# Softmax sums of an attention layer on TensorE: four strips of 32 PSUM rows instead of two of 64

### Which function is being tuned?

```python
q = _rope_headaxis((x @ Wq.T + bq).reshape(b, s, 16, 64)) / jnp.sqrt(64.)
k = _rope_headaxis((x @ Wk.T + bk).reshape(b, s, 16, 64))
v = (x @ Wv.T + bv).reshape(b, s, 16, 64)
...
scores = jnp.einsum('bcxhd,bcyhd->bhcxy', qc, k3)      # 256 queries, 768 keys
scores = jnp.where(valid[None, None], scores, -jnp.inf)
probs = jax.nn.softmax(scores, axis=-1)
ctx = jnp.einsum('bhcxy,bcyhd->bcxhd', probs, v3).reshape(b, s, e)
...
x = _layernorm(x + ctx @ Wo.T + bo)
x = _layernorm(x + ffn(x))
```

### Which lines change?

The ones products leave the loop over key segments. Once per step, four matmuls with 32 columns of ones write four strips of 32 rows: head 0 high half, head 0 low half, head 1 high half, head 1 low half. Z of a head is then the sum of two strips. At event C ScalarE copies each strip of Z into `cn` at the rows of its neighbour, VectorE adds `pv` and `cn`, and ln and exp run on `cn`.

```diff
-                    for lhs, probs in ((0, ph), (256, ph), (0, pl), (None, ph), (None, pl)):
+                    for lhs, probs in ((0, ph), (256, ph), (0, pl)):
                         for h in range(2):
                             v0 = vo + (2 * (c % 2) + h) * 64
-                            lhsT = ones[:] if lhs is None else vt[:, v0 + lhs:v0 + lhs + 64]
-                            o0 = p0 + (256 if lhs is None else 0)
                             c0 = h * 512 + st * 256 + p0
-                            ins = e.matmul(
-                                pv[q % 2][64 * h:64 * h + 64, o0:o0 + n], lhsT,
-                                probs[g % NPB][:, c0:c0 + n],
-                                start=(first and p0 == 0 and lhs == 0 and probs is ph),
-                                stop=(s % 5 == 4 and lhs is None and probs is pl),
+                            e.matmul(
+                                pv[q % 2][64 * h:64 * h + 64, p0:p0 + n],
+                                vt[:, v0 + lhs:v0 + lhs + 64], probs[g % NPB][:, c0:c0 + n],
+                                start=(first and p0 == 0 and lhs == 0 and probs is ph), stop=False,
                                 tile_position=(0, 64 * h), skip_group_check=True)
+
+                for h in range(2):
+                    for k, probs in enumerate((ph, pl)):
+                        strip = 64 * h + 32 * k
+                        c0 = h * 512 + st * 256
+                        ins = e.matmul(
+                            pv[q % 2][strip:strip + 32, 256:512], ones[:, 0:32],
+                            probs[g % NPB][:, c0:c0 + 256], start=False, stop=(s % 5 == 4),
+                            tile_position=(0, strip), skip_group_check=True)
                 ins.then_inc(s_pv, 1)
...
 (ScalarE, event C)
                 e.wait_ge(s_pv, 5 * q + 5)
-                e.activation(cn[:], pv[q % 2][:, 256:512], AF.Ln, bias=0.0,
+                for strip in range(4):
+                    to, of = 32 * strip, 32 * (strip ^ 1)
+                    ident_act(cn[to:to + 32, :], pv[q % 2][of:of + 32, 256:512]).then_inc(s_zx, 1)
+                e.wait_ge(s_zs, q + 1)
+                e.activation(cn[:], cn[:], AF.Ln, bias=0.0,
                              scale=1.0).then_inc(s_rz, 1)
...
 (VectorE, event C)
+                e.wait_ge(s_zx, 4 * q + 4)
+                e.tensor_tensor(cn[:], pv[q % 2][:, 256:512], cn[:], op=ALU.add).then_inc(s_zs, 1)
                 e.wait_ge(s_rz, 2 * q + 2)
                 e.tensor_tensor(cn[:], pv[q % 2][:, 0:256], cn[:], op=ALU.mult).then_inc(s_cfree, 1)
```

More of the change, by code:

```diff
@@ L401, in build_nc @@
     s_exp = sem("exp_done")
+    s_zx = sem("z_strips_crossed")
     s_rz = sem("z_inverse")
@@ L417, in build_nc @@
     s_p = sem("probs_split")
+    s_zs = sem("z_strips_added")
     s_cfree = sem("ctx_normed")
```

### What does the profiler show before the change?

How to read it: one execution, slowest core, us unless ns; L and a number is a source line. 1 busy time by engine, 2 the same in 40 slices (tenths; PEclk the granted TensorE clock), 3 DMA queues, 4 the chain that set the end, 5 groups by cost and what they waited for, 6 DMA issues and landing times.

```text
span 1384.2 us, 29912 instructions; the slowest of 8 cores (1367.3 to 1384.2 us)
## 1 busy us (share of the span) xinstructions
PE 1273.0 (92%) x11612; PEld 800.3 (58%) x11648; DVE 839.7 (61%) x1282; ACT 705.9 (51%) x1062; POOL 0.2 (0%) x4
## 2 busy tenths in 40 slices
PE   4999899899989989998998999899577999999996
PEld 3566655586755567775556777566343444444442
DVE  3645555655565565556556555657366776767764
ACT  3445355555645565554556555468353444444454
POOL 0000000000000000000000000000000000000000
PEclk9999899999999999999999999899888999999999
DMA  8410101301110120011011001024612221221001
GB/s 255 124 59 28 39 13 36 77 11 27 40 39 17 37 80 14 20 40 42 14 45 52 17 17 25 19 73 150 202 41 84 77 76 49 89 77 46 16 31 46
DMA packets 69100, 77.67 MB, mean 56 GB/s; under 512 B 21600, under 2 KB 55648, under 8 KB 68704
## 3 DMA queue, kind: packets, MB, share of 16 engines
q1 hardware_dynamic: 68960, 75.75, 18.9%
HBM read 54.76 MB, written 20.97 MB: 55 GB/s over the span
## 4 chain that ended last, share of the span: by engine, by line
PE 65%; DVE 16%; ACT 8%; issue 7%; DMA 2%; DVEq 1%; SPq 0%; ACTq 0%
PE pv L548 12%; PE pj L475 9%; PE pj L476 9%; PE pj L477 9%; PE sps L521 6%; PE pj L490 4%; PE pj L492 4%; PE pj L491 4%; PE pff L620 1%; PE pff L621 1%; PE pff L619 1%; DMA xr<-xq 1%; PE po L571 1%; PE po L572 1%; DVE tq L936 1%
## 5 line engine op out<-in xcount | busy, mean ns | idle before, releaser
L821 DVE TENSOR_TENSOR pl<-pf,ph 128x1024 bf16<-128x1024 f32 x160 | 190.4, 1222 | 48.5 <-ACT ph L667 46.6
L667 ACT ACTIVATE ph<-pf 128x1024 bf16<-128x1024 f32 x160 | 163.5, 1053 | 83.9 <-DVE pf L893 83.0
L755 ACT ACTIVATE pf<-sps,killb 128x1024 f32<-128x1024 f32 (+2 forms) x232 | 179.8, 846 | 6.4 <-DMA killb<-killb_hbm 2.7
L490 PE MATMUL pj<-wv_hi,xs 128*128 128x256 bf16 x608 | 169.1, 278 | 14.3 <-DVE vb L821 8.4
L491 PE MATMUL pj<-wv_lo,xs 128*128 128x256 bf16 x608 | 168.8, 278 | 0.0
L492 PE MATMUL pj<-wv_hi,xs 128*128 128x256 bf16 x608 | 168.8, 278 | 0.0
L475 PE MATMUL pj<-xs,wk_hi 128*128 128x512 bf16 x312 | 122.3, 392 | 31.7 <-DVE xs L821 13.0
L521 PE MATMUL sps<-qt,kt 64*128 64x256 bf16 (+1 forms) x2304 | 119.7, 252 | 4.0 <-ACT pf L755 2.2
L476 PE MATMUL pj<-xs,wk_hi 128*128 128x512 bf16 x312 | 122.1, 391 | 0.0
L477 PE MATMUL pj<-xs,wk_lo 128*128 128x512 bf16 x312 | 121.5, 389 | 0.0
L893 DVE TENSOR_TENSOR pf<-pf,mask 128x256 f32<-128x256 f32 (+1 forms) x192 | 90.7, 509 | 39.3 <-ACT pf L755 38.3
(11 more groups left out here) (136 smaller groups left out, 2197.2 us busy)
## 6 DMA issues: line engine op xcount, KB each, us to landing
xst<-xt SPq DMA_DIRECT2D x20, 512.0 KB, 8.1
xr<-xq SPq DMA_DIRECT2D x16, 512.0 KB, 3.9
out<-ot SPq DMA_DIRECT2D x16, 512.0 KB, 2.6
raw<-wk SPq DMA_DIRECT2D x8, 512.0 KB, 4.1
raw<-wvt SPq DMA_DIRECT2D x8, 512.0 KB, 5.1
raw<-wq SPq DMA_DIRECT2D x8, 512.0 KB, 5.3
wfr<-wf SPq DMA_DIRECT2D x16, 256.0 KB, 4.3
ctx_scr_hi<-cst_hi SPq DMA_DIRECT2D x64, 64.0 KB, 1.7
```

The costliest lines, as they stand in the source:

```text
L490: e.matmul(bank[:, 0:256], x_hi, w_hi[:, w], start=(kc == 0), stop=False)
L667: return e.activation(dst, src, AF.Identity, bias=bias, scale=1.0)
L755: ins = e.activation(dst[:, :, p0:p0 + n], src[:, :, p0:p0 + n], AF.Exp, bias=killb[:, key:key + 1], scale=1.0)
L821: sub = lambda o, a, b: e.tensor_tensor(o, a, b, op=ALU.subtract)
```

### How long did it take before?

| | |
|---|---|
| median of 3 runs (range) | 1385.89 us (1384.08 to 1387.14) |
| profiled execution, span of its slowest core | 1384.2 us |
| spans of the 8 cores, granted TensorE clock | 1367.3 to 1384.2 us, 0.966 to 0.972 |
| PE, matmul | 1273.0 us busy, 92% |
| PEld, weight load | 800.3 us, 58% |
| DVE, VectorE | 839.7 us, 61% |
| ACT, ScalarE | 705.9 us, 51% |
| 300 to 900 us: PE busy in each 100 us | 96.37, 92.16, 100.00, 93.87, 94.67, 93.51 |
| chain that ended last | PE 65%, DVE 16%, ACT 8%, issue 7%; the pv line L548 12% |

### Faster or slower?

New time over old: 1.0475, so slower.

| | before | after |
|---|---|---|
| median (range) | 1385.89 us (1384.08 to 1387.14) | 1453.08 us (1448.09 to 1590.28) |
| ratio, 95% interval | | 1.0475 (1.0453 to 1.0496) |
| profiled execution, span of the slowest core | 1384.2 us | 1451.3 us |
| granted clock, median of each die | 0.969, 0.969 | 0.960, 0.958 |

The change makes the kernel 67 us slower. Two of its five executions, 1469.90 and 1590.28 us, were slowed on one die that showed a lower granted clock, and are not in the ratio.

What follows compares the result with a forecast made beforehand. The prediction took the attention to be bound by TensorE. It summed 1386 - 35 (strips side by side) + 48 (array form changes) + 10 (added waits) = 1409 us, in a range of 1372 to 1435.

Steps and rivals of the forecast that it cites:

- the work of ScalarE and VectorE: Off TensorE, a unit's four added ScalarE copies and one VectorE add: mostly hidden, longer TensorE waits put at 10 us.
- the changes of array form on TensorE: In TensorE's stream: 48 us lost to added form changes against 35 us gained, 13 us more net.
- The step that failed most: Before each normalisation: half-idle ScalarE and VectorE and two pv banks hide about 2 us latency; 10 us of waits remain.
- The gain: Products with ones on TensorE: four strips side by side leave one 0.11 us slot; 320 steps save 35 us.
- The cost of changing form: On TensorE, strips behind each step: three more array form changes a group, 160 x 3 x 0.10 = 48 us.
- the prediction's other side: On TensorE: 64 to 32 columns costs nothing, 35 us gained against 10 us waits, 1361 us; faster by over 0.2%: 0.27.
- What TensorE's stream gains or loses: In the attention, TensorE is busy 92 to 100% from 300 to 900 us, so nearly all is on the path.

### Why was the prediction wrong?

The direction was right (slower), the size was not: 1409 us were forecast, at most 1435, and 1453 measured. Two terms of the sum were too small: the work of ScalarE and VectorE (10 us, measured 42) and the changes of array form on TensorE (13 us net, measured 22).

**The main cause: a longer chain before each normalisation.** Turning the four strips into Z put four ScalarE copies, a VectorE add and a trip back between the last sum and the freed PSUM bank, 3.65 us in place of 1.41 at the median. With this crossing put on the sums of the kernel before, without the strips, the kernel took 1430 us against 1388: 42 of the 67 us. With one copy instead of four it took 1407 us. With four such copies and an add made off the chain, where the freed bank does not depend on them, it took 1395 us, though ScalarE was as busy (813 us against 812). With the crossing TensorE waited 27 us in 19 places for the bank; without it, it never waited for it.

**The step that failed most** is the one that said both engines are half idle and two pv banks hide the latency, and put 10 us on it; alone it cost 42. Mean busy shares of 51% and 61% say how much more work an engine can take, and for that they were right: the same amount of work off the chain cost 6 us. They say nothing of latency. Whether two banks hide 2.2 us more is decided in the order of events. Half of the units are normalised in one round of the order, and their bank is wanted in the next. In the trace of the kernel before, 19 of them had only 0.37 to 1.77 us between the end of the normalisation and TensorE's next write to the bank, and exactly these 19 became the waits. The prediction did name the 2 us of latency, and did not ask when the bank was wanted.

**The gain was right.** The prediction had four strips run side by side in one slot. They start within 0.01 us, and where one set of four follows another at once, the two are 0.12 us apart, the 0.11 of a pair within rounding. "TensorE: Matmul & The Clock Gate" of the Trainium skill, Part 3, says that matmuls on different tiles of the array run at once, at some 4 ns a tile; the trace agrees, with 0.01 us from the first strip to the last.

**The cost of changing form was the right mechanism, too small a term.** The prediction took three more changes of array form a group at 0.10 us, 48 us in all. But the order puts two groups behind one another, so a run of four steps has seven more changes: the matmuls of the traces change form 801 times instead of 241, 560 more and not 480. Each costs about 0.12 us with the slower pairs behind it, an estimate from the distance of starts: 67 us less the 35 gained, 32 net instead of 13. With the strips alone TensorE's busy time rose by 31 us. That going from 64 to 32 columns over the same 128 rows might be free was the prediction's other side; it is not: 0.20 to 0.23 us from start to start where the pitch is 0.11. "TensorEngine Tiling (Array Packing)" of the Trainium skill, Key Properties, states that changing the tiling mode drains TensorE, while another tile of the same mode does not. By that rule every step pays twice, and the traces agree: 0.20 to 0.23 us at a change, 0.12 between two sets of strips with no change between them.

**What TensorE's stream gains or loses is not all on the path.** The prediction took it to be nearly so. The strips without the crossing cost 22 us, not the 31 of TensorE's busy time, and its idle time shrank from 111 to 104 us. With the strips done once for two steps instead of after each, 38 us of the stream were saved by the count and 20 us were seen: busy time fell by 30 us and idle time grew by 14, 9 of them in waits for the bank (31 us instead of 22). The two losses themselves did add up: 22 and 42 are 64 of the 67 us.

**What stays open.** Between the profiled executions without and with the crossing, 1384 and 1429 us, 27 us are waits for the bank, 9 are other idle time of TensorE, in part older waits that grew, and 9 are busy time at a lower granted clock. How the last two follow from the stalls on ScalarE and VectorE was not taken apart.

### What carries over to other kernels?

Before putting an operation between a sum and the bank that it frees, look for the place in the program order where that bank is wanted soonest, and compare its slack with the added latency; the busy shares of the engines answer another question. When packing small matmuls side by side, count the changes of array form over the real order and price each from the distance of two starts: here packing the strips saved 0.11 us a step, and its two changes cost 0.24. By these numbers, an estimate, saving a slot pays only if three or more such sets in a row share the two changes of form.

### What did the runs show of the hardware?

A change between 128\*64 and 128\*32 costs TensorE 0.09 us going in and 0.12 us coming out above the pitch of 0.11 to 0.12, the same size as the 0.10 of going to 128\*128 in the kernel before: that all 128 rows are kept makes it no cheaper.

A copy of 32 rows by 256 columns took ScalarE 0.375 us at the median, as long as the ln over all 128 rows and the same columns before the change (0.376 us), and as the one copy of all 128 rows (0.375 us). Four strips cost four times one.

A wait of TensorE can be followed by a lower clock, and need not be. In the changed kernel TensorE stood for 1.84 us before 440.37 and again before 502.62, each time for the bank. The 3 us behind each, with columns of stretch, busy time and count of PE, PEld, DVE, ACT and POOL, granted clock, DMA share and GB/s:

```profile
440.40:443.40 3.00, 3.00 (x28) 1.44 (x29) 0.94 (x3) 2.98 (x6) 0.00 (x0) 0.50 0.15 44
502.60:505.60 3.00, 2.98 (x34) 1.63 (x35) 2.79 (x4) 0.00 (x0) 0.00 (x0) 1.00 0.02 5
```

There are seven such waits in this trace. Behind three of them (440.37, 699.63 and 959.11) the granted clock was 0.50, which is 1.2 GHz, and behind the other four it was 1.00, 2.4 GHz. In the kernel before, at the three corresponding places (behind 421.38, 662.47 and 904.71), where TensorE had not waited, it was 1.00. What tells the three from the four was not tested.
